# Staging transposes spread over four PSUM banks, with filler products and one moved weight sum

## The diff under test

Chunks 0 to 3 are all transposed ahead of group 0, each in a bank of its own (chunk 3 in the bank that held V's product, so it waits until V is read), and chunks 4 and 5 behind it. Two filler products (identity times identity in bf16, 512 columns each, result unused) go between the key and query transposes of chunk 0, and two more behind chunk 5. ScalarE sums one half of the first weight matrix instead of two there, and copies chunk 3 ahead of group 0's distances; VectorE sums the other half behind its copy of chunk 2.

```diff
         def chunk_bank(n):
-            return pB[1 + (n + 1) % 3]
+            return pB[(2, 3, 1, 0)[n % 4]]
 
         def pe_eT(pe, n):
 
             what, c = CHUNKS[n]
             if n == 0:
+                pe.wait_ge(id_made, 1)
                 pe.wait_ge(e_set, 3)
                 pe.wait_ge(qk_put, TT)
                 pe.wait_ge(n_put, 2)
-            if n >= 3:
-                chunk_read(pe, n - 3)
+            if n == 3:
+                pe.wait_ge(v_read, 1)
+            if n >= 4:
+                chunk_read(pe, n - 4)
             bank = chunk_bank(n)
             parts = ((1, c), (0, c)) if what == "QK" else ((2, 2 * c), (2, 2 * c + 1))
             for i, (s, heads) in enumerate(parts):
                 if n == 0 and s == 0:
+                    pe_warm(pe, 2, pA[:, 3, :], ident_b)
                     pe.wait_ge(i_put, 4)
@@ ScalarE
             act_eT(a, 0)
-            for n in range(2):
-                act_wsum(a, 0, n)
+            act_wsum(a, 0, 0)
+            act_eT(a, 3)
             act_distances(a, 0)
-            act_eT(a, 3)
             act_eT(a, 5)
@@ VectorE
             dve_eT(v, 2)
+            dve_wsum(v, 0, 1)
             dve_eT(v, 4)
@@ TensorE
-            pe_eT(pe, 0)
-            pe_eT(pe, 1)
+            for n in range(4):
+                pe_eT(pe, n)
             pe_group(pe, 0)
-            for n in range(2, len(CHUNKS)):
+            for n in range(4, len(CHUNKS)):
                 pe_eT(pe, n)
+            chunk_read(pe, 2)
+            pe_warm(pe, 2, pB[1], ident_b)
             for m in range(1, GROUPS):
                 pe_group(pe, m)
```

## The program it belongs to

```python
# self-attention, 16 heads of 16, 256 tokens
q_norm_sq = jnp.sum(q * q, axis=-1, keepdims=True)
k_norm_sq = jnp.sum(k * k, axis=-1)[:, :, None, :]
qk = jnp.einsum('bhnd,bhmd->bhnm', q, k)
diff_sq = jnp.maximum(q_norm_sq + k_norm_sq - 2.0 * qk, 0.0)
denom = jnp.maximum((1.0 - q_norm_sq) * (1.0 - k_norm_sq), 1e-06)
cosh_arg = jnp.maximum(1.0 + 2.0 * diff_sq / denom, 1.0)
distance = jnp.where(cosh_arg > 1.0, jnp.arccosh(jnp.maximum(cosh_arg, 1.0 + 1e-12)), 0.0)
attn = jax.nn.softmax(-distance, axis=-1)
...
# feed-forward weights
scale = 1.0 / jnp.clip(jnp.mean(jnp.abs(w)), 1e-05)
```

## Baseline

| | before |
|---|---|
| median time | 108.36 us (three runs, 108.28 to 108.37) |
| the profiled execution's own time | 107.69 us |
| its span, slowest core (core 7) | 105.9 us |
| spans of the eight cores | 100.8 to 105.9 us |
| mean granted TensorE clock, core 7 / core 0 / core 4 | 0.838 / 0.902 / 0.915 |
| busy on core 7: PE, DVE, ACT, POOL | 77.7, 72.5, 62.9, 27.7 us |

### Its profile

One profiled execution on the slowest core, in us unless ns is written; L12 is line 12 of the kernel. 1 busy time (PEld: TensorE's weight loads), 2 busy tenths in 40 slices (PEclk: granted clock), 3 DMA queues, 4 the chain that ended last, 5 costly groups with the idle time before them and its releaser, 6 DMA issues.

```text
span 105.9 us, 1861 instructions; the slowest of 8 cores (100.8 to 105.9 us)
## 1 busy us (share of the span) xinstructions
PE 77.7 (73%) x740; PEld 59.5 (56%) x740; DVE 72.5 (68%) x153; ACT 62.9 (59%) x85; POOL 27.7 (26%) x31
## 2 busy tenths in 40 slices
PE   0089966969798817999369865967977859996850
PEld 0034535959687707986237544647856339883530
DVE  0420382264799999999987498689563958987751
ACT  4020569454998999999999236536426441951240
POOL 7060000000099940000049942000940400000310
PEclk9999997555555555559999999995899999999999
DMA  1989999700000000000000000000000000000002
GB/s 38 175 239 305 259 343 319 136 12 6 0 0 6 0 0 0 6 3 0 0 3 0 6 0 0 0 0 0 6 0 0 0 0 0 0 0 6 0 0 99
DMA packets 4752, 5.21 MB, mean 49 GB/s; under 512 B 1083, under 2 KB 3976, under 8 KB 4744
## 3 DMA queue, kind: packets, MB, share of 16 engines
q1 hardware_dynamic: 4600, 4.96, 17.6%
q10 hardware_dynamic: 144, 0.13, 0.4%
HBM read 4.83 MB, written 0.26 MB: 48 GB/s over the span
## 4 chain that ended last, share of the span: by engine, by line
PE 35%; ACT 25%; DVE 24%; issue 6%; DMA 5%; SPq 1%; DVEq 1%; ACTq 0%
ACT S L873 7%; DMA Wqk<-in_wqk 5%; PE pB L272 5%; PE pB L521 5%; ACT U L877 5%; PE pB L312 4%; PE pA L436 4%; ACT S L860 4%; DVE MX L650 2%; DVE U L598 2%; DVE U L588 2%; PE pB L341 2%; PE pA L341 2%; PE pB L450 2%; PE pA L506 2%
## 5 line engine op out<-in xcount | busy, mean ns | idle before, releaser
L960 POOL TENSOR_TENSOR U<-S,R 128x1024 f32<-128x1024 f32 x4 | 9.3, 2386 | 20.8 <-ACT R L864 20.8
L341 PE MATMUL pA<-QKT 20*128 20x128 f32 x80 | 6.1, 448 | 4.1 <-DVE U L598 3.2
L877 ACT ACTIVATE U<-S 128x2048 f32<-128x2048 f32 (+1 forms) x5 | 7.7, 1568 | 0.3
L436 PE MATMUL pA<-ident,R 128*77 128x128 f32 x32 | 5.7, 339 | 2.8 <-ACT R L882 2.8
L341 PEld LDWEIGHTS pA<-QKT 20*128 20x128 f32 x80 | 4.8, 319 | 5.2 <-DVE U L598 4.1
L873 ACT ACTIVATE S<-U 128x2048 f32<-128x2048 f32 x4 | 7.6, 1907 | 0.0
L436 PEld LDWEIGHTS pA<-ident,R 128*77 128x77 f32 x32 | 5.0, 191 | 3.6 <-ACT R L882 3.5
L361 PE MATMUL pB<-U,V 128*32 128x128 f32 x128 | 6.3, 348 | 0.7 <-ACT U L877 0.6
L254 PE MATMUL pB<-ident,XN 128*128 128x128 f32 x8 | 2.2, 364 | 5.8 <-DVE XN L705 5.4
L882 ACT ACTIVATE R<-R 128x308 f32<-128x308 f32 x8 | 3.6, 461 | 4.7 <-DVE R L655 4.7
L823 POOL TENSOR_SCALAR W<-Wst 128x2048 bf16<-128x2048 f32 x2 | 3.8, 1898 | 9.2 <-DVE Wst L817 9.2
(11 more groups left out here) (175 smaller groups left out, 211.3 us busy)
## 6 DMA issues: line engine op xcount, KB each, us to landing
Wst<-in_w SPq DMA_DIRECT2D x2, 1024.0 KB, 11.1
Wqk<-in_wqk SPq DMA_DIRECT2D x2, 256.0 KB, 5.4
XWkv<-in_xwkv SPq DMA_DIRECT2D x1, 512.0 KB
X<-in_x SPq DMA_DIRECT2D x1, 256.0 KB, 3.3
Wv<-in_wv SPq DMA_DIRECT2D x1, 256.0 KB, 6.2
Wo<-in_wo SPq DMA_DIRECT2D x1, 256.0 KB, 6.2
XWq<-in_xwq SPq DMA_DIRECT2D x1, 256.0 KB, 6.2
XWo<-in_xwo SPq DMA_DIRECT2D x1, 256.0 KB, 6.6
```

The lines of the kernel that those rows point to most:

```text
L341: last = pe.matmul(banks[:, i, o:o + P], left[rows, kt * P:(kt + 1) * P], QKT[rows, c, 1, qh * P:(qh + 1) * P], start=True, stop=True)
L436: last = pe.transpose(pA[0:NS, b, j * P:(j + 1) * P], PX[:, tt, G * b + j, :], ident[:, :])
L877: a.activation(U[:, m:m + n, :], S[:, m:m + n, :], ACT.Exp, scale=-1.0 if m in ONE_ROOT else -2.0).then_inc(w_made, n)
L960: e.tensor_tensor(U[:, m, :], a[:, m, :], b[:, m, :], ALU.add).then_inc(made, 1)
```

## Timing with the edit

Change in run time: -1.2%.

The changed kernel took 107.33 us (median of 6 runs, 106.19 to 107.91) against 108.37 us (108.13 to 108.41) for the kernel before: a ratio of 0.988, interval 0.984 to 0.993, so 1.2% faster. A later measurement gave 0.9935 (0.9902 to 0.9969), 107.22 against 108.1 us. Ratios leave out runs in which one die was disturbed; where too few were left, only a median is given.

What follows compares the result with a forecast made beforehand. The prediction took TensorE to bound the path between 14 and 28 us. Savings of 1.0 to 3.4 us on the slowest core, with a little lost downstream, were taken as 2.2 us: 106.2 us, range 104.6 to 107.6.

Steps and rivals of the forecast that it cites:

- a core like core 0: First stage, core keeping full clock: ScalarE's last copy and group 1 come about 1.6 us earlier.
- The eight left behind group 0: Transposes still behind group 0, eight instead of sixteen, were to take 1.2 us at full clock.
- Group 0 was to start 0.3 us later: First stage: eight transposes, 1.17 us, go into TensorE's 0.88 us idle stretch, so group 0 starts about 0.3 us later.
- a core with a low clock: First stage, core such as core 7 at 0.50: gains up to 3.4 us, or about 1.0 if the clock falls anyway.
- filling both waits: TensorE's idle 0.73 us before the inverses and 0.88 before group 0, filled: busy 12 to 20 us, clock stays high.
- The step that failed: From 28.17 us on VectorE, later ScalarE, carry the path without TensorE-dependent gaps; a microsecond saved should reach the end.
- a little lost downstream: Behind the first stage: an unsized small loss, where cores also differ by input transfers, allowed for in the 2.2 us gain.
- The way to the other side: More early TensorE activity lowers the clock in attention output and cross attention: 3 us or more, about 109.3 us; slower 0.08.
- the slowest core is a low-clock one: Whole kernel: the slowest core, which should gain 1.0 to 3.4 us, is likely one with a low clock.

## Review

### Why the prediction was right, and where it was wrong

Predicted were 106.2 us and a range of 104.6 to 107.6; measured 107.33 us. Direction and range held; the gain was forecast at 2.2 us and was 1.0. That the time still fell into the range is partly luck: the stage gained more than was reckoned, and the later stages lost more, and the two misses went against each other.

- **The main cause of the outcome.** The change keeps TensorE's clock at full speed in the first stage and takes away waits there. From the last write of the inverses to VectorE's first operation for group 2 it takes 8.59 us on every core, where the kernel before took 9.59 (one core), 11.1 (four) or 13.0 us (three). The clock was low for longer or more often later on and took 1.67 us back on the median core by 76 us. The slowest core gained 4.42 us in the stage against the slowest of before, and lost 2.99 us behind it. With twelve filler products in TensorE's later waits (from 45 to 69 us) and nothing else added, the changed kernel took 104.53 us against 107.22 on the same chip, 2.69 us less, and in its traced execution no core's clock fell at 70 us any more.
- **The stage's gain was right in kind and reckoned too small.** For a core like core 0, 1.6 us were forecast; from the inverses it was 2.5 us. The reckoning took core 0 for one that keeps its full clock. Its clock too was at 0.50 from 19.0 to 22.4 us, and its sixteen transposes took 3.35 us, where they take 2.10 at full clock. The eight left behind group 0 were reckoned at 1.2 us and took 1.09. Group 0 was to start 0.3 us later and started 2.08 us after the inverses in both kernels. For a core with a low clock up to 3.4 us were forecast and 4.4 measured.
- **That filling both waits keeps the clock high was right**: it was 1.00 from 14 to 22 us on all eight cores. The fillers are not needed for it. Without them the reordered kernel took 106.87 us against 107.63 for the kernel before, with the same full clock and the same 8.59 us; with fillers alone in the old order it took 106.2 us, and the stretch 9.59 us. So of the gain in the stage the clock is 1.5 us on four cores and 3.4 us on three, and order, banks and the moved weight sum together are 1.00 us.
- **The step that failed** is that nothing behind the first stage depends on TensorE, so that a microsecond saved there reaches the end with a little lost downstream. The little measured 1.67 us on the median core. TensorE is on the path in at least two places further on. At 44 to 47 us products and transposes close the first half of the self-attention: with the clock still at 0.50 there, as on cores 1 and 7, VectorE gets the result 1.2 us later. At 69 us TensorE waits 1.50 us for the second half's softmax of the cross attention, and the transposes, products and residuals behind that wait are on the path: from the last exponentials to the rounding of the feed-forward input the cores take 11.87 us at full clock and 15.41 where it fell at 70.5 us. Before, three of eight cores had their clock fall there, after, seven.
- **The way to the other side was the right mechanism with too large a size.** It named a later fall of the clock in the attention output and cross attention, at 3 us or more and 109.3 us. The falls came at 50 and at 70 us, and cost 3 us on the slowest core, but against a gain of 4.4 us there and not of 2.2, so the sum stayed positive. It took these stages to be at full speed before; but cores 5, 6 and 7, the three slowest, fell even then to 0.50 between 70 and 80 us. Its reason, more activity early, is not shown: with no filler in the kernel the falls came on all eight cores.
- **That the slowest core is a low-clock one was right before and after.** Before, those cores had a low clock in the first stage; with only the later waits filled the kernel before gained 0.3%, so the first stage bound it. After, in the two traced executions, it was the clock from 70 to 80 us, and in 11 of 12 runs of the later measurement the slowest core had a mean clock below 0.86.

What stays open: why the same wait is followed by a fall on more cores once the work stands about 2 us earlier, and why the clock comes back between 43 and 49 us, later on some cores than on others. No run moved the work in time with nothing else changed. That the distance of the work from earlier waits decides it is only argued.

### What to carry to other kernels

Where a stage shortens, look at the granted clock in every later stage on all cores, not only in the one changed and not only on one core: a wait of 1.5 us ahead of TensorE work on the path was worth 0 to 3.5 us here. Read a stage from the operation that opens it, not from the span's start: cores and executions differed by up to 3 us in when the inverses were ready, while the stage behind them took 8.59 us on each. Put filler products into such a wait, ahead of the instruction that waits: four of 0.26 us each were free. Three that ran just behind their wait took 0.25 us of the path at full clock, and 1.49 us of TensorE's time on a core whose clock was down. Fillers pay only in the stages that make the slowest core slow: the twelve gave 0.3% to the kernel that was bound by its first stage; twelve with one group moved gave the shortened one 2.5% (104.53 against 107.22 us). Four fillers in the first stage of the kernel before, with no reordering, gave 106.2 us against 107.63, as large a gain as the whole change.

### What the runs showed of the hardware

- The cores of one execution, with the same program, got different clocks: in the changed kernel's profile core 7 kept 1.00 from 48 to 90 us through the same wait of 1.50 us after which core 4 fell to 0.50 until 80.7 us. Even cores in step differed: cores 0 and 4 ended that wait at 69.04 and 69.05 us and fell at 70.3 and 70.5 us, but core 0 was back at 1.00 at 73.7 us and core 4 at 80.7.
- A fall can stay long while TensorE is mostly busy: core 4 was at 0.50 from 71 to 80 us with TensorE busy for 1.23 to 2.00 of every 2 us. The Trainium skill, "TensorE: Matmul & The Clock Gate", section "HAM oscillation — how this bites in real kernels", describes such falls after waits for input transfers; here the wait was for ScalarE, with a DMA share of 0.03 or less around it.
- What half the clock costs depends on the products: eight 128x128 transposes took 1.97 us instead of 1.09, 32 products onto 32 columns 1.95 instead of 1.32.
- In the first stage two fillers (0.59 us) in a wait of 0.7 us did as much for the clock as the reordering that removed the next wait, of 0.88 us, did, though with them that wait was still there.
